# Eps added on VectorE, x turned block by block, the context loaded second, and new orders of the steps

### What does this kernel compute?

```python
def _L0_xattn_ref(x, context, mask, Wq, Wkv, Wo, bo):      # 16 heads of 64
    q = x @ Wq
    k, v = jnp.split(context @ Wkv, 2, axis=-1)
    sim = jnp.einsum('bhid,bhjd->bhij', q, k) * SCALE
    sim = jnp.where(mask[:, None, None, :], sim, max_neg)
    sim = jnp.clip(sim, -5.0, 5.0)
    attn = jax.nn.softmax(sim, axis=-1)
    out = jnp.einsum('bhij,bhjd->bhid', attn, v)
    return out @ Wo + bo                                     # heads merged first

def _L0_ffn_ref(x, gate_W, gate_b, wi_W, wi_b, wo_W, wo_b, lora_A, lora_B):
    top1 = argmax(x @ gate_W.T + gate_b)
    base = x @ wi_W.T + wi_b
    for i in range(8):                                       # experts, rank 4
        inter = relu(base + (x @ lora_A[i].T) @ lora_B[i].T)
        out += (top1 == i) * (inter @ wo_W.T + wo_b)

x = x + tanh(g_xattn) * _L0_xattn_ref(_layernorm(x), ctx, mask, ...)   # x, ctx (16, 256, 256)
x = x + tanh(g_ffn) * _L0_ffn_ref(_layernorm(x), ...)
```

### What does the change do?

The addition of eps moves from GpSimd to VectorE, behind the moments. The normalised x signals each block of 128 tokens by itself, and TensorE turns a block as soon as it is there (outer loop over blocks, not over columns). WARM_UP goes from 11 to 6 and the fill of 6 stands ahead of the first turn, not behind it. The context moves from the fourth to the second load, and the first key step stands ahead of the first query step. All five lists have a new order; their heads are shown in full, the rest of them is cut.

```diff
@@ lists, first entries @@
 TENSOR_ORDER = (
-    "xT 0.0, fill 0.6, q 0.0, k 0.0, k 0.1, q 0.1, scores 0.0, scores 0.1, v 0.0, k 0.2, q 0.2, scores 0.2, "
-    "scores 0.3, v 0.1, v 0.2, v 0.3, xT 1.0, apply 0.0, scores 0.4, scores 0.5, q 0.3, k 0.3, apply 0.1, "
+    "fill 0.6, xT 0.0, k 0.0, q 0.0, q 0.1, scores 0.0, k 0.1, scores 0.1, q 0.2, k 0.2, scores 0.2, "
+    "scores 0.3, v 0.0, v 0.1, k 0.3, q 0.3, scores 0.4, scores 0.5, xT 1.0, apply 0.0, v 0.2, v 0.3, q 1.0, "
...
 SCALAR_ORDER = (
-    "hi:wq 0.0, hi:wk 0.0, xT 0.0, ctx 0.0, hi:wk 0.1, q 0.0, k 0.0, hi:wq 0.1, k 0.1, hi:wv 0.0, hi:wk 0.2, "
+    "ctx 0.0, hi:wk 0.0, xT 0.0, hi:wq 0.0, k 0.0, hi:wq 0.1, hi:wk 0.2, q 0.0, hi:wk 0.1, q 0.1, hi:wq 0.2, "
...
 VECTOR_ORDER = (
-    "x_stats 0.0, x_stats 0.1, x_norm 0.0, lo:wk 0.0, bounds 0.0, xT 0.0, lo:wq 0.0, ctx 0.0, q 0.0, lo:wk 0.1, "
-    "k 0.0, lo:wq 0.1, k 0.1, lo:wv 0.0, q 0.1, clip 0.0, lo:wq 0.2, clip 0.1, k 0.2, x_stats 1.0, x_stats 1.1, "
+    "x_stats 0.0, x_stats 0.1, x_norm 0.0, ctx 0.0, lo:wk 0.0, xT 0.0, lo:wq 0.0, k 0.0, bounds 0.0, lo:wq 0.1, "
+    "q 0.0, clip 0.0, q 0.1, k 0.1, clip 0.1, q 0.2, clip 0.2, k 0.2, x_stats 1.0, x_stats 1.1, clip 0.3, "
...
 GPSIMD_ORDER = (
-    "ones 0.0, x_rstd 0.0, lo:wk 0.2, x_rstd 1.0, sum 0.0, sum 0.1, sum 0.2, lo:wq 0.3, o 0.0, sum 0.4, "
-    "sum 0.6, o 0.1, o 0.2, lo:wi 0.0, o 0.3, sum 1.0, lo:wo 0.1, residual 0.0, sum 1.2, residual 1.0, sum 1.3, "
-    "lo:wf 0.0, x2_rstd 0.0, o 1.0, x2_bias 0.0, sum 1.5, lo:wf 0.1, sum 1.6, lo:wi 0.1, o 1.2, x2_rstd 1.0, "
-    "x2_bias 1.0")
+    "ones 0.0, x_rstd 0.0, lo:wk 0.1, lo:wq 0.2, lo:wk 0.2, lo:wv 0.0, lo:wk 0.3, lo:wq 0.3, x_rstd 1.0, "
+    "lo:wv 0.1, sum 0.4, lo:wo 0.1, sum 0.5, lo:gate 0.0, sum 0.6, residual 0.0, o 0.0, o 0.1, sum 0.7, "
+    "lo:wo 0.0, sum 1.0, sum 1.1, o 0.3, x2_rstd 0.0, lo:wi 0.0, o 1.0, residual 1.0, sum 1.4, sum 1.5, "
+    "x2_bias 0.0, sum 1.6, o 1.1, sum 1.7, x2_rstd 1.0, x2_bias 1.0")
 SYNC_ORDER = (
-    "x 0.0, w:wk 0.0, w:wq 0.0, ctx 0.0, w:wk 0.1, w:wq 0.1, row 0.0, w:gate 0.0, w:wv 0.0, w:wq 0.2, w:wk 0.2, "
-    "w:wv 0.1, x 1.0, w:wo 0.1, w:wq 0.3, w:wk 0.3, ctx 1.0, w:wf 0.1, w:wo 0.0, w:wi 0.0, w:wf 0.0, w:wi 0.1, "
+    "x 0.0, ctx 0.0, w:wk 0.0, w:wq 0.0, w:wq 0.1, w:wk 0.2, w:wk 0.1, w:wq 0.2, w:gate 0.0, w:wv 0.0, x 1.0, "
+    "w:wk 0.3, ctx 1.0, w:wq 0.3, w:wo 0.0, w:wf 0.0, row 0.0, w:wo 0.1, w:wv 0.1, w:wf 0.1, w:wi 0.0, "
...
-    WARM_UP = 11
+    WARM_UP = 6
@@ gpsimd @@
-            def rstd_of(out_, moments_, ready, done, b):
-                wait(pool, ready, b, IT - 1)
-                pool.tensor_scalar(var_eps[:, :], moments_[:, :, 1], EPS, None, ALU.add).then_inc(eps_added, 1)
-                count[0] += 1
-                pool.wait_ge(eps_added, count[0])
-                pool.tensor_tensor(out_[:, :], var_eps[:, :], neg_half[:, :], ALU.pow).then_inc(done, 1)
+            def rstd_of(out_, variances, ready, done, b):
+                wait(pool, ready, b)
+                pool.tensor_tensor(out_[:, :], variances[:, :], neg_half[:, :], ALU.pow).then_inc(done, 1)
@@ tensor @@
-            def turned(ps, src):
-                for c in range(KC):
-                    for i in range(IT):
+            def turned(ps, src, normed, b):
+                for i in range(IT):
+                    wait(pe, normed, b, i)
+                    for c in range(KC):
                         last = pe.transpose(ps[:, T * c + 128 * i:T * c + 128 * i + 128],
                                             src[:, i, 128 * c:128 * c + 128], ident[:, :])
@@ vector @@
                 for i in range(IT):
                     dve.bn_aggr(mo[:, i, :], st[:, i, :]).then_inc(mdone, 1)
+                wait(dve, mdone, b, IT - 1)
+                dve.tensor_scalar(variances[:, :], mo[:, :, 1], EPS, None, ALU.add).then_inc(vdone, 1)
 
             def normalise(src, mo, rs, ready, done, b):
                 wait(dve, ready, b)
                 for i in range(IT):
-                    last = dve.tensor_scalar(xn[:, i, :], src[:, i, :], mo[:, i, 0:1], rs[:, i:i + 1],
-                                             ALU.subtract, ALU.mult)
-                last.then_inc(done, 1)
+                    dve.tensor_scalar(xn[:, i, :], src[:, i, :], mo[:, i, 0:1], rs[:, i:i + 1], ALU.subtract,
+                                      ALU.mult).then_inc(done, 1)
```

More of the change, by code:

```diff
@@ L146, in gated_cross_attention_and_lora_ffn @@
         moments = sb("moments", [128, IT, 2])
-        var_eps = sb("var_eps", [128, IT])
+        var_eps, var_eps2 = sb("var_eps", [128, IT]), sb("var_eps2", [128, IT])
         rstd = sb("rstd", [128, IT])
@@ L198, in gated_cross_attention_and_lora_ffn @@
         stats_done, moments_done = event("stats_done", IT), event("moments_done", IT)
-        x_normed = event("x_normed", 1)
+        eps_added = event("eps_added", 1)
+        x_normed = event("x_normed", IT)
         clipped, den_turned, inverted, inv_spread, o_normed = (
@@ L204, in gated_cross_attention_and_lora_ffn @@
         stats2_done, moments2_done = event("stats2_done", IT), event("moments2_done", IT)
-        x2_normed = event("x2_normed", 1)
+        eps2_added = event("eps2_added", 1)
+        x2_normed = event("x2_normed", IT)
         pick, down_ready = event("pick", 8), event("down_ready", 1)
@@ L225, in gated_cross_attention_and_lora_ffn @@
         ident_zero, ident_ready, pool_const = sem_of("ident_zero"), sem_of("ident_ready"), sem_of("pool_const")
-        eps_added = sem_of("eps_added")
         ones_set, bounds_set = sem_of("ones_set"), sem_of("bounds_set")
@@ L351, in _ @@
                                base=-(3 * ER + 1), pattern=[[0, 1]], channel_multiplier=1).then_inc(pool_const, 1)
-            count = [0]
-            def rstd_of(out_, moments_, ready, done, b):
-                wait(pool, ready, b, IT - 1)
-                pool.tensor_scalar(var_eps[:, :], moments_[:, :, 1], EPS, None, ALU.add).then_inc(eps_added, 1)
-                count[0] += 1
-                pool.wait_ge(eps_added, count[0])
-                pool.tensor_tensor(out_[:, :], var_eps[:, :], neg_half[:, :], ALU.pow).then_inc(done, 1)
+            def rstd_of(out_, variances, ready, done, b):
+                wait(pool, ready, b)
+                pool.tensor_tensor(out_[:, :], variances[:, :], neg_half[:, :], ALU.pow).then_inc(done, 1)
             for what, b, k in GPSIMD:
@@ L390, in _ @@
                 elif what == "residual":
-                    wait(pool, x_normed, b)
+                    wait(pool, x_normed, b, IT - 1)
                     pool.wait_ge(biases_scaled, 1)
@@ L396, in _ @@
                     pool.wait_ge(pool_const, 1)
-                    rstd_of(rstd, moments, moments_done, rstd_ready, b)
+                    rstd_of(rstd, var_eps, eps_added, rstd_ready, b)
                 elif what == "x2_rstd":
-                    rstd_of(rstd2, moments2, moments2_done, rstd2_ready, b)
+                    rstd_of(rstd2, var_eps2, eps2_added, rstd2_ready, b)
                 elif what == "x2_bias":
-                    wait(pool, x2_normed, b)
+                    wait(pool, x2_normed, b, IT - 1)
                     pool.tensor_tensor(x_s[b][:, :, :], x_s[b][:, :, :],
@@ L535, in _ @@
                 elif what == "xT":
-                    wait(pe, x_normed, b)
-                    turned(ps, xn).then_inc(xT_mm, 1)
+                    turned(ps, xn, x_normed, b).then_inc(xT_mm, 1)
                 elif what == "x2T":
-                    wait(pe, x2_normed, b)
-                    turned(ps, xn).then_inc(x2T_mm, 1)
+                    turned(ps, xn, x2_normed, b).then_inc(x2T_mm, 1)
                 elif what == "scores":
@@ L663, in sub, with layer_stats @@
                 dve.tensor_tensor(out_, in_, as_f32(hi), ALU.subtract).then_inc(done, 1)
-            def layer_stats(src, st, mo, done, mdone, b, i):
+            def layer_stats(src, st, mo, variances, done, mdone, vdone, b, i):
                 dve.bn_stats(st[:, i, :], src[:, i, :]).then_inc(done, 1)
@@ L780, in _ @@
                         dve.wait_ge(x_loaded[b], 16)
-                    layer_stats(x_s[b], stats, moments, stats_done, moments_done, b, k)
+                    layer_stats(x_s[b], stats, moments, var_eps, stats_done, moments_done, eps_added, b, k)
                 elif what == "x2_stats":
                     wait(dve, x2_ready, b, k)
-                    layer_stats(x_s[b], stats2, moments2, stats2_done, moments2_done, b, k)
+                    layer_stats(x_s[b], stats2, moments2, var_eps2, stats2_done, moments2_done, eps2_added, b, k)
                 elif what == "x_norm":
```

### Where does the old version spend its time?

How to read it: one execution, slowest core, us unless ns; L and a number is a source line. 1 busy time by engine, 2 the same in 40 slices (tenths; PEclk the granted TensorE clock), 3 DMA queues, 4 the chain that set the end, 5 groups by cost and what they waited for, 6 DMA issues and landing times.

```text
span 121.9 us, 2782 instructions; the slowest of 8 cores (120.4 to 121.9 us)
## 1 busy us (share of the span) xinstructions
PE 115.6 (95%) x1126; PEld 100.0 (82%) x1126; DVE 84.1 (69%) x154; ACT 55.5 (45%) x84; POOL 47.3 (39%) x56
## 2 busy tenths in 40 slices
PE   5988999999999999999969999999999999999991
PEld 5967989886886978759739995886879998999990
DVE  0337889996779989999964769779937485262611
ACT  4045598569559596576630034652832111005300
POOL 5200041396202504459999835799150024000000
PEclk9999999999999999999999999999999999999999
DMA  3789999994000000000000000031000000110011
GB/s 86 169 303 246 357 332 228 312 319 175 0 0 5 3 0 0 8 0 0 0 8 0 0 0 5 0 90 66 0 0 0 5 0 2 41 43 5 0 43 43
DMA packets 3884, 8.82 MB, mean 72 GB/s; under 512 B 560, under 2 KB 1072, under 8 KB 3872
## 3 DMA queue, kind: packets, MB, share of 16 engines
q1 hardware_dynamic: 3872, 8.65, 23.6%
HBM read 8.13 MB, written 0.52 MB: 71 GB/s over the span
## 4 chain that ended last, share of the span: by engine, by line
PE 83%; DVE 7%; DMA 5%; ACT 1%; issue 1%; SPq 1%
PE o_ps L571 11%; PE s_ps L555 10%; PE g_ps L651 6%; PE g_ps L510 6%; PE g_ps L502 6%; PE g_ps L515 6%; DMA wq_in<-in_Wq 5%; PE g_ps L525 4%; PE s_ps L627 3%; PE g_ps L655 3%; PE g_ps L627 3%; PE g_ps L528 3%; PE g_ps L532 3%; PE den_ps L577 3%; DVE exp_sum L757 2%; PE g_ps L589 2%
## 5 line engine op out<-in xcount | busy, mean ns | idle before, releaser
L752 DVE SCALAR_TENSOR_TENSOR s_ps<-s_ps,bound 128x1024 f32<-128x1024 f32 x16 | 19.5, 1224 | 1.6 <-PE s_ps L555 1.6
L442 ACT ACTIVATE exp_s<-s_ps 128x1024 f32<-128x1024 f32 x16 | 16.3, 1023 | 2.8 <-DVE s_ps L752 2.8
L384 POOL TENSOR_TENSOR exp_sum<-exp_s 128x512 f32<-128x512 f32 x10 | 13.3, 1333 | 7.8 <-ACT exp_s L442 7.8
L571 PE MATMUL o_ps<-exp_s,v 128*32 128x256 f32 x256 | 15.5, 382 | 0.0
L388 POOL TENSOR_TENSOR oT_lo<-o_raw,oT_hi 128x512 fp32r<-128x512 f32 x6 | 8.7, 1448 | 15.4 <-ACT oT_hi L408 15.4
L571 PEld LDWEIGHTS o_ps<-exp_s,v 128*32 128x32 f32 x256 | 7.5, 109 | 5.2 <-issue 0.2
L408 ACT ACTIVATE qT_hi<-g_ps 128x512 fp32r<-128x512 f32 x8 | 4.8, 596 | 13.8 <-PE g_ps L515 13.8
L357 POOL TENSOR_SCALAR var_eps<-moments 128x2 f32<-128x2 f32 x4 | 0.9, 215 | 19.4 <-DVE moments L671 19.4
L555 PE MATMUL s_ps<-qT_hi,kT_hi 64*128 64x256 f32 x64 | 7.3, 308 | 0.0
L663 DVE TENSOR_TENSOR qT_lo<-g_ps,qT_hi 128x512 fp32r<-128x512 f32 x8 | 5.5, 682 | 2.2 <-ACT qT_hi L408 2.2
L408 ACT ACTIVATE kT_hi<-g_ps 128x512 fp32r<-128x512 f32 x8 | 4.8, 597 | 4.3 <-PE g_ps L515 4.3
(11 more groups left out here) (135 smaller groups left out, 305.6 us busy)
## 6 DMA issues: line engine op xcount, KB each, us to landing
wk_in<-in_Wk SPq DMA_DIRECT2D x4, 256.0 KB, 7.9
wq_in<-in_Wq SPq DMA_DIRECT2D x4, 256.0 KB, 8.2
wv_in<-in_Wv SPq DMA_DIRECT2D x2, 512.0 KB, 9.6
wo_in<-in_Wo SPq DMA_DIRECT2D x2, 512.0 KB, 13.2
wf_in<-in_wf SPq DMA_DIRECT2D x2, 512.0 KB, 15.7
wi_in<-in_wi SPq DMA_DIRECT2D x2, 512.0 KB, 16.9
c_in<-in_ctxT SPq DMA_DIRECT2D x2, 257.0 KB, 9.7
x_s<-in_x SPq DMA_DIRECT2D x2, 256.0 KB, 6.7
```

The costliest lines, as they stand in the source:

```text
L384: pool.tensor_tensor(*sum_of(k), ALU.add).then_inc(gpsimd_sum, 1)
L442: act.activation(exp_s[:, k % 4, :, :, :], s_ps[k % 2][:, :, :, :], ACT.Exp, scale=SCALE) \
L571: pe.matmul(o_ps[rows, half, :], v[:, j, 4 * k + n, 32 * half:32 * half + 32], exp_s[:, slot, h, j, :], start=half + j == 0, stop=j == JC - 1,
L752: dve.scalar_tensor_tensor(s, s, -LIMIT, limit.to_broadcast([128, 2 * JC, T]), ALU.max, ALU.min).then_inc(clipped, 1)
```

### How long did it take before?

| | |
|---|---|
| time, median of 3 | 123.7 us (123.68 to 124.54) |
| profiled execution's own time | 123.85 us |
| its span (slowest core; the 8 cores) | 121.9 us (120.4 to 121.9) |
| TensorE busy | 115.6 us (95%) |
| VectorE busy | 84.1 us (69%) |
| ScalarE busy | 55.5 us (45%) |
| GpSimd busy | 47.3 us (39%) |
| granted TensorE clock, by core | 0.997 to 1.000 |

### What did the forecast say?

TensorE was taken to bound the kernel from its first projection on. The head's 1.5 us at most, part of a 1.02 us stall removed and 0.5 to 1 us of new stalls netted 1.1 us off: 122.6 us, range 121.5 to 124.2.

### Did it help?

The kernel now needs 1.1% less time.

The changed kernel takes 122.92 us against 123.91 us for the kernel before, run in turn with it (medians of 20 executions each); the ratio is 0.9891, with a 95% interval of 0.9867 to 0.9916. That is 1.1% faster.

The account below looks back on a forecast made before the run.

Parts of the forecast that it names:

- The forecast of the head: Loads and first projections: start 1.05 us earlier plus 0.45 us of gaps closed, 1.5 us off at most.
- the way from the landing to the start: Third load to first projection: ScalarE rounds wk from 7.76 for 0.6 us, key step starts at about 8.4.
- The gaps closed behind the start: First projections: about 0.45 us lost waiting for the rests of x, saved by running key and query steps without a gap.
- that the load holds the first projection: Head before: third load (wq) holds ScalarE until 7.76, three roundings follow, first projection starts at 9.44.
- that the moved identity products and the idle behind the turn are hidden: Around the first turn of x: one more warm-up product ahead and shorter idle behind were claimed not to show.
- Eps on VectorE and the turn by blocks: Ahead of the turned x: saves about 0.2 us, but hidden, as ScalarE takes it only after wk.
- the one long stall: Before a denominator product waiting for VectorE's sum: 1.02 us, of which the new orders remove part.
- new ones: Behind the head: the new orders add about 0.5 to 1 us of new stalls.
- The way to the other side: Rests on GpSimd and VectorE sums late at two or three 1 us steps: 125.2 us; slower by over 1%: 0.12.

### Why was the prediction right, and which of its steps missed?

The main cause: the first projection starts earlier on the slowest core, because it now needs a context that is rounded while ScalarE would wait, and one weight that is rounded the moment its load lands. On the slowest core 0.78 us lie between that landing and the first projection, where 1.68 us lay before; with the load itself 0.28 us earlier, the start moves from 9.44 to 8.26 us. The first key and query steps then run without a wait, in 3.06 us instead of 3.68. TensorE is busy for 108.43 of the 109.24 us from there to 117.5 us, so the last product follows: 1.45 us earlier on the slowest core of the profiled executions, 1.08 us in the median core; the measured ratio is 0.9891, 1.35 us of 123.9. With the old loads, the old first steps and the old place of the identity products put back in the changed kernel nothing was left (124.10 us, ratio 1.0004). With these products alone put back behind the turn of x, 1.00 of the 1.45 us stayed on the slowest core (ratio 0.9904). The order of the loads and that of the first steps were only changed together, so their shares are not shown.

The forecast of the head came out, with one lucky part. The key step was forecast to start at 8.4 us and started at 8.26, but only because its load landed 0.28 us earlier than was assumed; in the median core the third load came no earlier than before (6.92 against 6.80 us), so this is scatter between the cores, and from the landing it took 0.78 us, where the forecast had 0.64. So the way from the landing to the start gave 0.90 us, where 1.05 was forecast. The gaps closed behind the start were put at 0.45 us and measured 0.62, as before the change the three groups behind the wait ran slower too (0.74, 0.60 and 0.49 us on the chain, against 0.47 us each after). Together that is 1.52 us, against a forecast of 1.5 at most; with the early landing the slowest core was 1.79 us ahead behind the first two steps.

A step that missed: that the load holds the first projection. It was read from the slowest core and holds for it, and by 0.1 and 0.2 us for two others. On the other five the 1.50 us of identity products behind the turn ran right up to the first projection, and the rounded x was ready 0.2 to 0.5 us ahead of it. Taking the key step first with those products left behind the turn still gave 0.9904, since the time is that of the slowest core: the latest core started at 8.61 instead of 9.44 us, and all of them at 8.18 to 8.61. But in the median core this left only 0.25 us of the 1.08 at the last product; there the move of the products gives the rest, because it was they that held it. With them moved the starts spread again as widely as before (7.10 to 8.26 us, against 8.41 to 9.44), only 1.2 to 1.3 us earlier at both ends.

A step that missed by leaving something out: that the moved identity products and the idle behind the turn are hidden. In one run the idle went with a loss behind it. With these products moved ahead in the kernel before, and nothing else changed, TensorE stood still for 1.4 to 1.9 us behind the turn on three of eight cores, the granted clock there was 0.52 to 0.59 from 10.3 to 13.7 us (1.00 on every core of the kernel before), and the kernel took 125.33 us, 0.9% longer. On core 0 it was 0.52 behind the idle of 1.9 us and 1.00 from 13.7 us on. In the changed kernel the idle behind the turn is at most 0.56 us on any core of the trace, and 3 of 120 cores in its timed executions have a mean clock of 0.983 to 0.986 as in that kernel (in executions of 124.2 and 124.8 us). So, as far as these executions show, the key step taken first is also what makes that move affordable.

Eps on VectorE and the turn by blocks were put at 0.2 us and called hidden. From the start of the statistics to the first scaling of x it takes 2.14 us instead of 2.26, and to the end of the turn 3.37 us instead of 3.71 in the median core, so the saving ahead of the turned x is 0.34 us. On the slowest core it is hidden; on two of the eight cores of the changed kernel the first projection follows the turn without idle, so there the turn still sets the start. With them alone in the kernel before, the last product came 0.09 us earlier in the median core. By the time they aren't hidden: that kernel measured a ratio of 0.9943 (0.9915 to 0.9971). But the kernel before ran at 124.3 us in the mean beside it and at 123.9 to 124.0 in two other series, and together with the new orders, under the old loads and first steps, eps and the turn measured 1.0004. What is left of the 0.6% stays open.

Behind the head, the forecast was that a part of the one long stall would go and 0.5 to 1 us of new ones come. The stall of 1.02 us (a denominator product waiting for VectorE's sum, which took 2.41 us beside GpSimd's split of a weight) went whole; new waits of 0.5 and 0.2 us came ahead of a score step, and half a microsecond was lost up to the first value step, where the trace lists no wait. From the end of the first two projections (1.34 us ahead) to the last product (1.08 us ahead) the net cost was 0.26 us; the forecast had 0.4. So the net was about right, while each side of it was larger: 1.02 us gained, 1.3 lost. But the orders aren't just a cost: with the new loads and first steps in front of the old orders, only 0.63 us of a saving of 1.06 was left at the last product, because the old stall stayed, and on the slowest core the first value step, at its old place in the list, now waited 0.3 us for its weight. The head saves, and the orders behind it hold what it saves.

The way to the other side, sums and rests late by 2 or 3 us, didn't come about; it did show at small scale. Two scalings of x took 2.91 us beside GpSimd's 2.41 us split, and 0.73 us at the start without one. The stretch of the two scalings is longer by 2.18 us, close to the length of the split, and it was the second of the two that took 2.57 us; the first took 0.41.

### What carries over to other kernels?

When the engine that bounds a kernel is busy from its first real product on, start it with the operands that can be made ready while the loads still come, and leave one short step between the last landing and the first product; then see that the lists behind are reordered to match, or a part of the saving leaks away (here 0.43 of 1.06 us). Read the start on every core and not only on the slowest: here seven of eight cores stood at a second limit or within 0.2 us of it, and it is the next one once the first is gone. Filler products placed behind a step may look like dead time: here, with them moved ahead and nothing in their place, three of eight cores had a granted clock of 0.52 to 0.59 from 10.3 to 13.7 us, where all eight had 1.00 before. So move them only if real work takes their place, and read the clock of every core in that stretch.

### What did the runs show of the hardware that was not expected?

With the identity products moved ahead in the kernel before, on core 0 an idle of 1.9 us behind the turn's 0.60 us, after identity products without a gap from 1.6 to 6.7 us, was followed by a lower granted clock a few products into the real work, not at once: the first group at 9.31 us still took 0.73 us (0.74 in the kernel before), and the clock was 1.00 from 9 to 10 us, 0.78 from 10.0 to 10.3, 0.50 from 10.3 to 13.0 and 0.58 from 13.0 to 13.7. In that profiled execution the three cores that stood still for 1.4 to 1.9 us show it and the five that stood still for 0.7 to 1.1 us don't; over nine timed executions 30 of 72 cores have a mean clock of 0.983 to 0.986, as those three have (0.985, 0.985, 0.986). With the old loads and first steps in the changed kernel, a core that stood still for 1.31 us, behind six identity products, kept 1.00 from 8.5 to 13.7 us.

The landing of one and the same load differs widely over the cores of one execution: ScalarE could begin to round the first query weight, third among the loads, between 5.91 and 7.76 us in the kernel before. This spread alone, 1.85 us, is larger than the whole effect of the change, and through the slowest core it is part of the time.
